# Normed rows brought to the feature partitions by VectorE and DMAs instead of TensorE transposes

## What was changed

The x that the norm reads is loaded a second time, straight into `n_tok`, and normalised in place. VectorE then turns it with 16 transposes, each over 32 partitions and 256 columns (32x32 blocks), whose outputs go to the partitions and columns where the following product wants them (`turned`, in the place of `y_tok`). The middle norm is turned by one VectorE transpose over all 128 partitions, in which every 32x32 block stays on its own partitions (`blocks`), and SyncE issues 16 DMAs of 32 partitions each that carry the blocks to their partitions in `turned`. ScalarE and VectorE split from `turned` in SBUF instead of from the `side` banks. The last layer of every chunk takes the order that only the last chunk had: the first two row tiles without the last hidden tile, then with it.

```diff
...
     dense_raw = place("dense_raw", 2 * DT * D, over=y_at)[0]
+    turned = place("turned", DT * S, over=y_at)[0]
+    blocks = place("blocks", DT * S, over=xT_hi_at)[0]
...
+    def moved(k):
+        return col(turned, k).rearrange("p (b t m) -> p t b m", b=4, t=TT)
+    def own_order(t, k):
+        return col(t, k).rearrange("p (t b m) -> p t b m", b=4, t=TT)
     def half_of(t, h):
         return t[:, :].rearrange("p (k s) -> p k s", k=DT)[:, :, h * H:(h + 1) * H]
...
                 sp.dma_start(x_tok[:, :].rearrange("p (j d) -> p j d", j=TT),
                              x_in[a, :, :].rearrange("(j p) d -> p j d", p=P)).then_inc(x_loaded, 16)
+            def load_n(a):
+                sp.dma_start(n_tok[:, :].rearrange("p (j d) -> p j d", j=TT),
+                             x_in[a, :, :].rearrange("(j p) d -> p j d", p=P)).then_inc(n_loaded, 16)
             def load_piece(n, done):
                 name, c = pieces[n]
                 sp.dma_start(piece_place(n, w_raw), sources[name][:, c:c + PIECE]).then_inc(done, 16)
...
             read_flag(sp, low_any, 0)
             with sp.If_ne(low_any, 0):
                 raw_weights(0, FLAG_PIECES[0])
+            sp.wait_ge(fT0_psum, 2)
+            load_n(1)
             read_flag(sp, low_any, 1)
             with sp.If_ne(low_any, 0):
                 raw_weights(1, FLAG_PIECES[1])
...
             with sp.If_ne(low_any, 0):
                 sp.wait_ge(hid_psum[1], HT)
                 raw_weights(2, range(len(pieces)))
-            store(sp, 0)
+            def move_blocks(a):
+                sp.wait_ge(blocks_set, a)
+                for b in range(4):
+                    for c in range(4):
+                        sp.dma_start(
+                            turned[32 * c:32 * c + 32, :].rearrange("p (k b m) -> p k b m", k=DT, b=4)[:, :, b, :],
+                            blocks[32 * b:32 * b + 32, :].rearrange("p (k c m) -> p k c m", k=DT, c=4)[:, :, c, :]
+                            ).then_inc(mid_moved, 16)
             with sp.Fori(1, CHUNKS - 1) as i:
+                move_blocks(i)
+                load_n(i + 1)
+                store(sp, i - 1)
                 load_x(i + 1)
-                store(sp, i)
+            move_blocks(CHUNKS - 1)
+            store(sp, CHUNKS - 2)
             store(sp, CHUNKS - 1, 0, 2)
             store(sp, CHUNKS - 1, 2, 1)
             sp.wait_ge(out_stored, 16 * CHUNKS + 48)
...
                     h(2, *range(HT))
                     return
                 for k in range(DT):
-                    high(col(xT_hi, k), side[k][:, :], xT_psum, DT * a + k + 1, xT_hi_set)
+                    high(col(xT_hi, k), col(turned, k), x_turned, a, xT_hi_set)
                 if isinstance(f, int) and f == 0:
                     set_flag(2)
                 h(1, 4)
...
                 probs_high(a, 3)
                 h(2, *range(3, HT))
                 for k in range(DT):
-                    high(col(fT_hi, k), side[k][:, :], fT_psum, DT * f + k + 1, fT_hi_set)
+                    high(own_order(fT_hi, k), moved(k), mid_moved, 256 * a, fT_hi_set)
                 for o in range(HT):
                     first_layer(f, o)
                 first_high(f, HT - 1)
...
                 return col(y_tok, j, D)
             def norm_x_stats(a):
-                dve.wait_ge(x_loaded, 16 * a)
+                dve.wait_ge(n_loaded, 16 * a)
                 for h in range(2):
-                    norm_stats("x", a, h, x_tile)
+                    norm_stats("x", a, h, n_tile)
                     add_eps("x", a, h)
             def norm_x_apply(a):
                 for h in range(2):
-                    norm_apply("x", a, h, n_tile, x_tile)
+                    norm_apply("x", a, h, n_tile, n_tile)
+            def turn_x(a, *quarters):
+                dve.wait_ge(normed["x"], TT * a + TT)
+                if quarters[0] == 0:
+                    dve.wait_ge(out_stored, 16 * a)
+                for b in quarters:
+                    rows = n_tok[32 * b:32 * b + 32, :].rearrange("p (t k c m) -> p t k c m",
+                                                                  t=TT, k=DT, c=4)
+                    for c in range(4):
+                        cols = turned[32 * c:32 * c + 32, :].rearrange("p (k t b m) -> p t k b m",
+                                                                       k=DT, t=TT, b=4)
+                        last = dve.transpose(cols[:, :, :, b, :], rows[:, :, :, c, :])
+                if quarters[-1] == 3:
+                    last.then_inc(x_turned, 1)
+            def turn_mid(a):
+                dve.wait_ge(normed["mid"], TT * a + TT)
+                dve.transpose(blocks[:, :].rearrange("p (c t m) -> p t c m", t=TT, m=32),
+                              n_tok[:, :].rearrange("p (t c m) -> p t c m", t=TT, m=32)
+                              ).then_inc(blocks_set, 1)
             def first_gated(f, o):
                 dve.wait_ge(lin_psum, HT * f + o + 1)
...
                 dve.wait_ge(rstd_set["att"], 2 * a + h + 1)
+                if h == 0 and not (isinstance(a, int) and a == 0):
+                    dve.wait_ge(x_loaded, 16 * a)
                 for j in (2 * h, 2 * h + 1):
                     dve.scalar_tensor_tensor(x_tile(j), att_tile(j), rstd["att"][:, j:j + 1], x_tile(j),
                                              ALU.mult, ALU.add).then_inc(x_updated, 1)
...
                     for o in tiles:
                         hidden(f, layer, o)
-                early = isinstance(f, int) and f == 0
-                if early:
-                    norm_x_stats(a)
-                if early:
-                    h(1, 0)
-                    norm_x_apply(a)
-                    h(1, 1)
-                else:
-                    h(1, 0, 1)
                 if a is None:
-                    h(1, *range(2, HT))
+                    h(1, *range(HT))
                     h(2, *range(HT))
                     for j in range(TT):
                         read_out(f, j)
...
                             finish_out(f, j - 1)
                     finish_out(f, TT - 1)
                     return
-                if not early:
-                    norm_x_stats(a)
+                norm_x_stats(a)
+                h(1, 0)
+                norm_x_apply(a)
+                turn_x(a, 0, 1)
+                h(1, 1)
+                turn_x(a, 2, 3)
                 h(1, 2)
-                if not early:
-                    norm_x_apply(a)
                 h(1, 3)
                 for k in range(DT):
-                    low(col(xT_lo, k), side[k][:, :], col(xT_hi, k), xT_hi_set,
+                    low(col(xT_lo, k), col(turned, k), col(xT_hi, k), xT_hi_set,
                         DT * f + k + 1, xT_lo_set)
                 h(1, 4)
                 for e in range(DT):
...
                 h(2, 5)
                 norm_mid_apply(a, 1)
                 shifts(a)
+                turn_mid(a)
                 h(2, 6, 7)
                 for k in range(DT):
-                    low(col(fT_lo, k), side[k][:, :], col(fT_hi, k), fT_hi_set,
+                    low(own_order(fT_lo, k), moved(k), own_order(fT_hi, k), fT_hi_set,
                         DT * f + k + 1, fT_lo_set)
+                dve.wait_ge(fT_lo_set, DT * f + DT)
                 read_out(f, 0, 1)
                 norm_out_stats(f, 0)
                 read_out(f, 2, 3)
...
-            def transposes(a, n, done):
-                for h in range(2):
-                    pe.wait_ge(normed[n], TT * a + 2 * h + 2)
-                    for k in range(DT):
-                        for j in (2 * h, 2 * h + 1):
-                            last = pe.transpose(side[k][:, j * P:(j + 1) * P],
-                                                n_tok[:, j * D + k * P:j * D + (k + 1) * P],
-                                                ident[:, :])
-                        if h == 1:
-                            last.then_inc(done, 1)
...
                 if some[-1] == HT - 1:
                     last.then_inc(ff_psum, 1)
+            def last_layers(f, full):
+                for some in (range(HT - 1), range(HT - 1, HT)):
+                    for j in (0, 1):
+                        last_layer(f, j, full, some)
+                for j in (2, 3):
+                    last_layer(f, j, full)
             low_any = pe.alloc_register("pe_low_any")
             def sum_low_sums(stage):
...
             def to_scores(f, a, full):
                 for o in range(HEAD, 4):
                     hidden(f, 1, o, full)
-                transposes(a, "x", xT_psum)
                 if isinstance(f, int) and f == 0:
                     sum_low_sums(2)
                 hidden(f, 1, 4, full)
...
                 attend(f, 3)
                 for o in range(4, HT):
                     hidden(f, 2, o, full)
-                transposes(a, "mid", fT_psum)
-                for j in range(TT):
-                    last_layer(f, j, full)
```

(12 more changed lines are left out.)

## The computation

```python
x = x + layernorm(attention(layernorm(x), qk, ov))      # causal, softmax(n qk n^T / 16) n ov
x = x + layernorm(ffn(layernorm(x)))

def ffn(n):                                             # 256 -> 1024 -> 1024 -> 1024 -> 256
    h = silu(n @ w1.T * w1_s) * (n @ w2.T * w2_s)       # layer 0
    h = gelu(h @ h1.T * h1_s)                           # layer 1
    h = gelu(h @ h2.T * h2_s)                           # layer 2
    return h @ w3.T * w3_s                              # last layer
```

## The kernel as it stood

| what | value |
| --- | --- |
| time, median of 3 runs | 793.47 us (793.35 to 793.66) |
| profiled execution: its time, its span | 793.89 us, 792.1 us |
| TensorE busy | 782.1 us (99%) |
| VectorE, ScalarE, GpSimd busy | 457.2, 323.4, 110.8 us |
| chain that ended last, share on TensorE | 97% |
| statistics of x on VectorE, one chunk | 440.45 to 442.92 us |
| one hidden tile on VectorE | a cast of 0.43 us and a subtraction of 0.69 us, overlapping a little |
| TensorE begins layer 1, layer 0 of a chunk | at 431.37 us, at 416.84 us |
| single load of x on SyncE's queue, its issue | 0.38 us |
| store of 128 KB, issue to landing | 1.7 us |

### One profiled run, no edit

How to read it: one execution, slowest core, us unless ns; L and a number is a source line. 1 busy time by engine, 2 the same in 40 slices (tenths; PEclk the granted TensorE clock), 3 DMA queues, 4 the chain that set the end, 5 groups by cost and what they waited for, 6 DMA issues and landing times.

```text
span 792.1 us, 10947 instructions
## 1 busy us (share of the span) xinstructions
PE 782.1 (99%) x4110; PEld 670.6 (85%) x4110; DVE 457.2 (58%) x1155; ACT 323.4 (41%) x504; POOL 110.8 (14%) x134
## 2 busy tenths in 40 slices
PE   8999999999999999999999999999999999999996
PEld 7888888888888888888888888888888888888886
DVE  4895376744666446764467535575465753656335
ACT  5673614435243442435325253252622536134120
POOL 4735010200111001200012001020010200102001
PEclk9999999999999999999999999999999999999999
DMA  9700000100001000010000000010000100000000
GB/s 346 300 27 1 0 1 1 54 2 0 1 1 53 0 0 0 0 53 0 0 0 26 26 0 0 0 53 0 0 0 0 53 0 0 0 0 27 0 1 29
DMA packets 10678, 20.90 MB, mean 26 GB/s; under 512 B 672, under 2 KB 8992, under 8 KB 9248
## 3 DMA queue, kind: packets, MB, share of 16 engines
q1 hardware_dynamic: 9808, 19.79, 6.8%
q10 hardware_dynamic: 848, 0.80, 0.3%
HBM read 16.40 MB, written 4.19 MB: 26 GB/s over the span
## 4 chain that ended last, share of the span: by engine, by line
PE 97%; DVE 2%; DMA 0%; issue 0%; ACT 0%; POOL 0%; POOLq 0%; DVEq 0%
PE main L1072 59%; PE main L1041 13%; PE side L950 4%; PE side L1089 4%; PE side L949 4%; PE side L948 4%; PE main L1089 3%; PE side L970 2%; PE main L1259 1%; PE side L1014 1%; PE side L1259 1%; PE side L1181 0%; DMA x_tok<-in_x 0%; PE side L1216 0%; PE side L1189 0%
## 5 line engine op out<-in xcount | busy, mean ns | idle before, releaser
L1072 PE MATMUL main<-hid_hi,w 128*128 128x512 f32 x1024 | 400.8, 391 | 0.0
L1072 PE MATMUL main<-hid_lo,w 128*128 128x512 f32 x1024 | 399.2, 390 | 0.0
L1072 PEld LDWEIGHTS main<-hid_lo,w 128*128 128x128 f32 x1024 | 192.4, 188 | 38.7
L1072 PEld LDWEIGHTS main<-hid_hi,w 128*128 128x128 f32 x1024 | 192.4, 188 | 38.6
L442 ACT ACTIVATE hid_new<-main,scales 128x512 f32<-128x512 f32 x128 | 88.1, 689 | 324.2 <-PE main L1072 323.8
L691 DVE CAST hid_hi<-hid_new 128x512 fp32r<-128x512 f32 x128 | 55.9, 437 | 247.6 <-ACT hid_new L442 247.1
L602 DVE TENSOR_TENSOR hid_lo<-hid_new,hid_hi 128x512 fp32r<-128x512 f32 x128 | 90.2, 705 | 4.4
L1041 PE MATMUL main<-fT_lo,w 128*128 128x512 f32 x224 | 87.2, 389 | 0.0
L1041 PE MATMUL main<-fT_hi,w 128*128 128x512 f32 x224 | 87.2, 389 | 0.0
L417 ACT ACTIVATE gated<-main,scales 128x512 f32<-128x512 f32 x56 | 38.6, 690 | 78.3 <-PE main L1041 78.3
L329 POOL TENSOR_TENSOR att_rstd<-att_var_eps,neg_half 128x2 f32<-128x2 f32 x16 | 11.0, 688 | 321.3 <-DVE att_var_eps L724 321.3
(11 more groups left out here) (155 smaller groups left out, 1049.1 us busy)
## 6 DMA issues: line engine op xcount, KB each, us to landing
w_raw<-in_h SPq DMA_DIRECT2D x8, 1024.0 KB, 19.0
x_tok<-in_x SPq DMA_DIRECT2D x7, 512.0 KB, 3.9
out<-y_tok SPq DMA_DIRECT2D x7, 512.0 KB, 2.9
w_raw<-in_w SPq DMA_DIRECT2D x3, 1024.0 KB, 9.9
x_tok<-in_x ACTq DMA_DIRECT2D x1, 256.0 KB, 3.9
x_tok<-in_x SPq DMA_DIRECT2D x1, 256.0 KB, 3.6
dense_raw<-in_ov SPq DMA_DIRECT2D x1, 256.0 KB, 4.1
dense_raw<-in_qk ACTq DMA_DIRECT2D x1, 256.0 KB, 4.8
```

The lines of the kernel that those rows point to most:

```text
L1072: last = pe.matmul(main[o % 4][:, :], w_tile(f"h{n}", k, o * P, P), x, start=start, stop=stop)
```

## Timing with the edit

| what | before | after |
| --- | --- | --- |
| time, median | 793.57 us (793.35 to 794.01, 4 runs) | 840.87 us (840.41 to 841.74, 4 runs) |
| profiled execution: its time, its span | 793.89 us, 792.1 us | 840.41 us, 838.6 us |
| chain that ended last, share on TensorE | 97% | 53% |
| mean granted clock of TensorE | 0.999 | 0.981 |

The account below looks back on a forecast made before the run. TensorE, busy for 99% of the span, was taken to bound the kernel. From 793.5 us, 12.2 us of removed transposes were subtracted and 7 x 1.1 us of waits added: 789 us, range 781 to 800.

Parts of the forecast that it names:

- The gain of 12.2 us, and 781.3 us if nothing waits: On TensorE, seven chunks: 14 groups of eight transposes removed, 0.87 us each, save 12.2 us, giving 781.3 us without waits.
- The reordered last layer: Last layer of each chunk: its new order hides the latency that the transposes hid; no separate size given.
- The wait for x, put at 0.5 us per chunk: Ahead of the queries: low part ready at about 449.6 us, TensorE wants it at 449.5; 0.5 us per chunk.
- The turn was sized at 0.35 us: VectorE, before the queries: sixteen turns of x at about 0.35 us each, 5.5 us, sized by the normalising.
- The wait for the middle norm, put at 0.6 us per chunk: Ahead of layer 0: transposed input ready between 415 and 417.3 us, wanted at 415.97; 0.6 us per chunk.
- 0.38 to 0.5 us per DMA issue: SyncE's 16 DMAs of the middle norm: earlier issues about 0.5 us, one in isolation 0.38; last leaves 411.3 to 413.5.
- layer 0's second gate tile: In layer 0: last layer's read-outs queue on VectorE and can hold this tile; no size of its own.
- The forecast's own worst case: Turns of 0.45 us or more, queries wait 2 us, slow DMAs, layer 0 waits 1.5: 806 us; chance of slower 0.28.

## Review

### Why the prediction was wrong

The main cause of the 47 us: in each of seven chunks TensorE has to wait for both replacements of its transposes, and its clock falls to half behind one of the waits. The waits listed make 41 us and the clock about 12 us, against 12 us of transposes saved. Sixteen small VectorE instructions deliver x too late for the queries, and sixteen DMA issues of SyncE deliver the middle norm too late for layer 0. With x turned by a single instruction and the middle norm carried by four DMAs, the kernel took 781.5 us, 59.4 us less than the changed one; repairing one alone gave 813.9 and 809.3 us. (Both repairs leave blocks on partitions where the products do not want them: they price the lateness and are no better kernel.)

- **The gain of 12.2 us, and 781.3 us if nothing waits: right.** The forecast counted each TensorE microsecond of the removed transposes in full: fourteen groups of 0.87 us on the chain. With both late arrivals repaired 781.5 us was measured. The reordered last layer did hide the latency that the transposes had hidden: no wait shows there.
- **The wait for x, put at 0.5 us per chunk: mis-sized.** The forecast added up VectorE's work from the residual to the low part of x, and came out level with the moment at which TensorE wants it. VectorE began its residual 2.41 us after the first product of layer 1, as before (2.42 us), and every step but one took what the forecast gave it. The turn was sized at 0.35 us, from four normalisings of 256 columns in 1.38 us. Those took 0.41 us each and overlapped; a turn took 0.436 us and the next began only 0.45 us after it. Sixteen of them made 7.2 instead of 5.5 us, and the queries began 2.1 us late (479.12 us, where the hidden tile before them let them start at 477.03 us). Of that, 0.2 us is a reading: the forecast took the start of the queries before the change from the chain, 450.40 us, and the timeline has 450.23 us. The Trainium skill, "VectorE: DVE Perf Modes", section "Two Vector instructions with no wait between them", gives as a model that an instruction whose input or output starts in another quadrant (a group of 32 partitions) than the one before starts only when every earlier one has finished. The trace agrees: each turn writes to another quadrant than the one before, and none overlaps the next. No run here tried turns that stay in one quadrant.
- **The wait for the middle norm, put at 0.6 us per chunk: mis-sized most.** The forecast took 0.38 to 0.5 us per DMA issue from loads out of HBM. An issue from SBUF to SBUF took 0.64 us, whether it moved 32 or 128 KB, sixteen took 10.2 instead of 6 to 8 us, and layer 0 began 2.8 us late (440.30 to 443.13 us). The last layer's read-outs, which VectorE does behind it, then held layer 0's second gate tile for nearly another 1 us, which the forecast had named without giving it a price of its own.
- **What was missing altogether: the clock.** The forecast's sum had no term for it. The twelve products that make the queries took 4.45 instead of 2.72 us at a granted clock that fell to 0.50, behind a wait of 2 us. Eight products put into that gap, whose results nobody reads, brought them back to 2.86 us. The Trainium skill, "TensorE: Matmul & The Clock Gate", Part 1, says that a gate lets only half of the pulses through when TensorE has not been busy lately; the trace agrees with its two levels. The forecast's own worst case had the wait for x in full, 2 us per chunk, and 1.5 us ahead of layer 0, and came to 806 us. It lacked 12 us of clock, the rest of the wait ahead of layer 0 and the one ahead of the second gate tile.

The sum by what was measured, per chunk: 2.8 us ahead of layer 0, 1.0 us ahead of the second tile, 2.1 us ahead of the queries and 1.7 us of slower query products are 7.6 us, 53 us in seven chunks. Chunk 0 waited 4.9 instead of 1.9 us for x, and its queries took 4.98 instead of 4.45 us, which adds 3.5 us. That makes about 57 of the 59.4 us.

### What to carry to other kernels

Where one engine sets the time, work moved off it is free only if its replacement arrives before the engine comes to that place; lay the replacement's latency, instruction by instruction and issue by issue, against that moment, and take a sum without slack for a loss. Count small instructions and DMA issues by their number: here one VectorE transpose over all 128 partitions cost 1.25 us and the same elements in sixteen cost 7.2 us, and four issues cost 2.6 us where sixteen cost 10.2 us. A wait on TensorE can cost more than its length, because the clock may fall behind it: here a wait of 2 us cost another 1.6 us in most chunks. So price it with that.

### What the runs showed of the hardware that was not expected

- In the changed kernel the granted clock fell once per chunk, behind one of the waits, and removing or filling that wait moved the fall to the other. With both waits it fell at the queries in all seven chunks and never in layer 0, although layer 0's wait was longer (2.68 against 1.93 us). With x turned by one instruction, and so only layer 0's wait left, it fell there in all seven. With the gap ahead of the queries filled it fell in layer 0 in five of seven, and in chunk 0, where part of the gap stayed, at the queries too. With four DMAs, and so only the queries' wait left, it fell at the queries in five of seven: not behind a wait of 1.92 us, and behind one of 1.95 us. No wait's own length foretold it in these runs, and what decides it stays open. The price is much alike wherever it falls: with it the queries took 4.45 instead of 2.86 us, and layer 0, where its wait alone was left, 16.13 instead of 14.53 us in most chunks.
- An issue of a DMA from SBUF to SBUF on SyncE's queue took 0.64 us for 64 runs of 512 bytes and 0.65 us for 256 such runs. The loads of x from HBM, with 512 rows of 1 KB, took 0.38 to 0.45 us in the same runs. Why the two kinds differ was not tried.
